# Sparse-board network: quarters of 64 samples from each block, psq work moved between engines

### What is the reference?

```python
wp = wfts @ ft_w.T + ft_b            # wfts, bfts: 1024 x 5120; ft_w: 257 x 5120
bp = bfts @ ft_w.T + ft_b
w, wpsqt = wp[:, :256], wp[:, 256:]
b, bpsqt = bp[:, :256], bp[:, 256:]
acc = stm * concat([w, b]) + (1 - stm) * concat([b, w])
x = clip(acc, 0, 1)
x = clip(x @ l1_w.T + l1_b, 0, 1)    # 512 -> 32
x = clip(x @ l2_w.T + l2_b, 0, 1)    # 32 -> 32
return x @ l3_w.T + l3_b + (wpsqt + bpsqt) * (stm - 0.5)
```

### What does the change do?

A quarter becomes 64 samples from each of the two blocks, in psq, the first layer and the output, so each output transfer has eight pieces of 64 samples. In the same diff the psq of slots 12 and 13 goes from TensorE to VectorE, the casts of slots 32 and 36 from VectorE to ScalarE, and the two `side` operations from VectorE to ScalarE; unit 0's psq has its own accumulator (in the space of `hidden0`), summed at slot 25 instead of 20; the flag is written ahead of the last psq and read behind it.

```diff
-ACT_CAST = {s for s in range(FIRST, SLOTS) if s % 2 == 1} | {24}
+ACT_CAST = {s for s in range(FIRST, SLOTS) if s % 2 == 1} | {24, 32, 36}
-PE_PAIRS = {3 * KS + 1: (0, 2), 15 * KS: (12,)}
+PE_PAIRS = {3 * KS + 1: (0, 2)}
+PSQ_SUM = 25
+        psq_first = hidden0.rearrange("p i n -> p (i n)").rearrange("p (k n) -> p k n", n=WIDE)
+        def samples_of(tile, q):
+            return tile.rearrange("p (b q n) -> p q b n", b=BLKS, q=QUARTERS)[:, q]
-        def dve_sides(dve):
+        def act_sides(act):
             for at in (0, BATCH):
-                nc.vector.tensor_scalar(side[:, at:at + UNIT], side[:, UNIT:BATCH], -1.0, 1.0,
-                                        ALU.mult, ALU.add).then_inc(sides_ready, 1)
+                nc.scalar.activation(side[:, at:at + UNIT], side[:, UNIT:BATCH], ACT.Identity, bias=ones[:, 0:1],
+                                     scale=-1.0).then_inc(sides_ready, 1)
+        def psq_sums(run):
+            return psq_first if run == 0 else psq_acc
...
-            return out[unit * UNIT:(unit + 1) * UNIT].rearrange("(q c) a -> q (c a)", q=QUARTERS)
+            return out[unit * UNIT:(unit + 1) * UNIT].rearrange("(b q c) a -> q b (c a)", b=BLKS, q=QUARTERS)
-                samples = psq[:, q * P:(q + 1) * P]
+                samples = samples_of(psq[:, :], q)
+            part = BLOCK // QUARTERS
             for i in (m, MT + m):
-                for q in range(b0 * QUARTERS // BLKS, b1 * QUARTERS // BLKS):
-                    done = nc.tensor.matmul(L1_BANK[quarter(q), :],
+                for q in range(QUARTERS):
+                    done = nc.tensor.matmul(L1_BANK[quarter(q), b0 * part:b1 * part],
                                             con[:, C_W1 + i * HID:C_W1 + (i + 1) * HID],
-                                            hidden0[:, i, q * P:(q + 1) * P], start=(begins and i == 0),
+                                            samples_of(hidden0[:, i, :], q)[:, b0:b1], start=(begins and i == 0),
                                             stop=(i == 2 * MT - 1), skip_group_check=True)
-            sp.dma_start(unit_rows(1), y_last[:, :]).then_inc(out_landed[1], 16)
+            sp.dma_start(unit_rows(1), y_last[:, :].rearrange("q (b c) -> q b c", b=BLKS)).then_inc(out_landed[1], 16)
...
+            act.wait_ge(ones_set, 4)
+            act.wait_ge(hidden0_ready[0], MT)
+            act_sides(act)
             act.wait_ge(y_done[0], 1)
...
-                if s == PER:
+                if s == PSQ_SUM:
...
+                if s == SLOTS - 1:
+                    dve.wait_ge(flag_sum_ready, 1)
+                    nc.vector.tensor_scalar(flag[:, :], FLAG_AT, 1.0, None, ALU.min).then_inc(flag_ready, 1)
                 if s not in PE_PSQ:
                     wait_landed(dve, s)
                     add_psq(s)
+                if s == SLOTS - 1:
+                    dve.wait_ge(flag_ready, 1)
+                    general = dve.value_load(flag[0:1, 0:1], min_val=0, max_val=1)
-            dve.wait_ge(flag_sum_ready, 1)
-            nc.vector.tensor_scalar(flag[:, :], FLAG_AT, 1.0, None, ALU.min).then_inc(flag_ready, 1)
             dve_hidden1(dve, 0)
-            dve.wait_ge(flag_ready, 1)
-            general = dve.value_load(flag[0:1, 0:1], min_val=0, max_val=1)
...
             dve_psq_sum(dve, 1, 1)
-            dve_sides(dve)
```

More of the change, by code:

```diff
@@ L344, in dve_mix_both, with dve_drain @@
             nc.vector.tensor_scalar(halves, halves, 0.0, 1.0, ALU.max, ALU.min).then_inc(hidden0_ready[1], 1)
-        def dve_drain(dve, phase, drained):
+        def psq_sums(run):
+            return psq_first if run == 0 else psq_acc
+        def dve_drain(dve, phase, drained, run):
             b = PSQ_BANKS[phase]
-            acc = psq_acc[:, 0].rearrange("p (b n) -> p b n", n=COLS)
+            acc = psq_sums(run)[:, 0].rearrange("p (b n) -> p b n", n=COLS)
             nc.vector.tensor_tensor(acc, bank[:, b:b + BLKS, :], acc, ALU.add).then_inc(drained, 1)
         def dve_psq_sum(dve, phase, run):
-            nc.vector.tensor_tensor(psq_acc[:, 0], psq_acc[:, 0], psq_acc[:, 1], ALU.add).then_inc(psq_step[run], 1)
+            acc = psq_sums(run)
+            nc.vector.tensor_tensor(acc[:, 0], acc[:, 0], acc[:, 1], ALU.add).then_inc(psq_step[run], 1)
             dve.wait_ge(psq_step[run], 1)
-            sides = psq_acc[:, 0].rearrange("p (b c n) -> p b c n", c=2, n=BLOCK)
-            total = psq_acc[:, 1, 0:UNIT].rearrange("p (b n) -> p b n", n=BLOCK)
+            sides = acc[:, 0].rearrange("p (b c n) -> p b c n", c=2, n=BLOCK)
+            total = acc[:, 1, 0:UNIT].rearrange("p (b n) -> p b n", n=BLOCK)
             nc.vector.scalar_tensor_tensor(total, sides[:, :, 0, :], psq_bias[:, 0:1], sides[:, :, 1, :],
@@ L361, in dve_psq_sum @@
             nc.vector.scalar_tensor_tensor(psq[:, :], side[:, phase * UNIT:(phase + 1) * UNIT], 0.5,
-                                           psq_acc[:, 1, 0:UNIT], ALU.subtract, ALU.mult).then_inc(psq_ready[run], 1)
+                                           acc[:, 1, 0:UNIT], ALU.subtract, ALU.mult).then_inc(psq_ready[run], 1)
         def dve_hidden1(dve, run):
@@ L571, in _ @@
                     act_black(act, 0, m, 0, BLKS, 2)
+                act.wait_ge(hidden0_ready[2], MT)
                 act.wait_ge(g_phase_done, 2)
+            act.wait_ge(ones_set, 4)
+            act.wait_ge(hidden0_ready[0], MT)
+            act_sides(act)
             act.wait_ge(y_done[0], 1)
@@ L575, in _ @@
             act.wait_ge(y_ready[0], 1)
-            act.dma_start(unit_rows(0), y[0:P:HID, :]).then_inc(out_landed[0], 16)
+            act.dma_start(unit_rows(0), y[0:P:HID, :].rearrange("q (b c) -> q b c", b=BLKS)).then_inc(out_landed[0], 16)
         @block.vector
@@ L595, in add_psq @@
                     before = KS * psq_before(s) + kk
-                    acc, weight = psq_acc[:, kk], con[:, C_WP + s % PER * KS + kk:C_WP + s % PER * KS + kk + 1]
+                    acc, weight = psq_sums(s // PER)[:, kk], con[:, C_WP + s % PER * KS + kk:C_WP + s % PER * KS + kk + 1]
                     if before >= KS:
@@ L660, in _ @@
                     dve.wait_ge(psq_added, KS * psq_before(s) - 1)
-                    dve_drain(dve, 0, psq_drained)
+                    dve_drain(dve, 0, psq_drained, 0)
                     dve.wait_ge(psq_drained, 1)
-                if s == PER:
+                if s == PSQ_SUM:
                     dve.wait_ge(side_landed, 16)
-                    dve.wait_ge(psq_added, KS * psq_before(s))
+                    dve.wait_ge(psq_added, KS * psq_before(PER))
                     dve.wait_ge(con_landed, 16)
@@ L670, in _ @@
                     dve_psq_sum(dve, 0, 0)
+                    dve.wait_ge(psq_ready[0], 1)
                 if s == LOW_SUM:
@@ L679, in _ @@
                         dve_mix(dve, 0, m, 0, BLKS, 0, m)
-                if s == PER:
-                    dve.wait_ge(psq_ready[0], 1)
+                if s == SLOTS - 1:
+                    dve.wait_ge(flag_sum_ready, 1)
+                    nc.vector.tensor_scalar(flag[:, :], FLAG_AT, 1.0, None, ALU.min).then_inc(flag_ready, 1)
                 if s not in PE_PSQ:
@@ L705, in _ @@
                     dve.wait_ge(g_zeroed, (2 * MT + BLKS + 1) * (phase + 1))
-                    dve_drain(dve, phase, g_drained)
+                    dve_drain(dve, phase, g_drained, 2)
                     dve.wait_ge(g_drained, phase + 1)
```

### What does the profiler show before the change?

How to read it: one execution, slowest core, us unless ns; L and a number is a source line. 1 busy time by engine, 2 the same in 40 slices (tenths; PEclk the granted TensorE clock), 3 DMA queues, 4 the chain that set the end, 5 groups by cost and what they waited for, 6 DMA issues and landing times.

```text
span 162.0 us, 2111 instructions
## 1 busy us (share of the span) xinstructions
PE 157.6 (97%) x797; PEld 125.1 (77%) x797; DVE 143.6 (89%) x160; ACT 120.7 (75%) x76; POOL 1.7 (1%) x9
## 2 busy tenths in 40 slices
PE   8799999999999999999999999999999999999993
PEld 2577688888888886888888888888888888788871
DVE  0559596999994999999999999999999999979992
ACT  3337698999999996989999999999595995400000
POOL 4000000000000000000000000000000000000000
PEclk9999999999999999999999999999999999999998
DMA  4999999999999996999999998799098800000000
GB/s 163 387 413 410 418 415 414 428 420 419 420 420 410 410 424 235 415 425 423 388 403 427 405 398 305 259 328 421 32 344 324 368 4 0 2 0 4 0 4 1
DMA packets 8955, 48.12 MB, mean 297 GB/s; under 512 B 1128, under 2 KB 1392, under 8 KB 4464
## 3 DMA queue, kind: packets, MB, share of 16 engines
q1 hardware_dynamic: 8504, 47.56, 73.5%
q10 hardware_dynamic: 440, 0.42, 0.8%
HBM read 47.97 MB, written 0.00 MB: 296 GB/s over the span
## 4 chain that ended last, share of the span: by engine, by line
DVE 33%; issue 18%; PE 1%; DVEq 0%
DVE psq_acc L602 12%; DVE x_cast L590 7%; DVE hidden L342 2%; DVE diff L338 2%; DVE black L339 2%; DVE psq_acc L354 2%; DVE hidden L344 1%; DVE psq_acc L358 1%; DVE diff L307 1%; DVE diff L311 1%; DVE hidden L313 1%; DVE hidden L315 1%; DVE psq L361 0%; DVE psq_acc L600 0%; PE bank L414 0%
## 5 line engine op out<-in xcount | busy, mean ns | idle before, releaser
L738 PE MATMUL bank<-x_cast,w_hi 128*128 128x512 f32 x320 | 100.2, 391 | 1.1 <-DVE x_cast L632 1.0
L738 PE MATMUL bank<-x_cast,w_lo 128*128 128x512 f32 x320 | 99.6, 389 | 0.0
L602 DVE SCALAR_TENSOR_TENSOR psq_acc<-raw,con,psq_acc 128x1024 f32<-128x1024 f32 x64 | 78.0, 1279 | 0.2 <-DMA raw<-x 0.2
L528 ACT ACTIVATE shared<-raw 128x4096 uint8<-128x4096 uint16 x20 | 72.3, 3617 | 0.2
L738 PEld LDWEIGHTS bank<-x_cast,w_hi 128*128 128x128 f32 x320 | 59.6, 188 | 15.6 <-issue 2.1
L738 PEld LDWEIGHTS bank<-x_cast,w_lo 128*128 128x128 f32 x320 | 60.1, 188 | 12.7
L535 ACT CAST x_cast<-raw 128x2048 fp32r<-128x2048 f32 x19 | 36.2, 1908 | 9.6 <-PE bank L738 6.8
L590 DVE CAST x_cast<-raw 128x2048 fp32r<-128x2048 f32 x16 | 19.5, 1221 | 0.8 <-DMA raw<-x 0.8
L582 DVE TENSOR_TENSOR w_lo<-raw,w_hi 128x1024 fp32r<-128x1024 f32 x8 | 9.8, 1221 | 4.9 <-ACT w_hi L519 4.9
L632 DVE CAST x_cast<-raw 128x1024 fp32r<-128x1024 f32 (+1 forms) x13 | 7.1, 567 | 7.7 <-DMA raw<-head 7.6
L574 ACT ACTIVATE shared<-bank,con 128x128 f32<-128x128 f32 x1 | 0.4, 367 | 17.7 <-PE bank L434 17.7
(11 more groups left out here) (54 smaller groups left out, 37.0 us busy)
## 6 DMA issues: line engine op xcount, KB each, us to landing
raw<-x SPq DMA_DIRECT2D x35, 1024.0 KB, 8.0
raw<-head SPq DMA_DIRECT2D x8, 512.0 KB, 8.6
raw<-w SPq DMA_DIRECT2D x8, 512.0 KB, 8.9
raw<-head SPq DMA_DIRECT2D x5, 256.0 KB, 5.2
side<-stm SPq DMA_DIRECT2D x1, 512.0 KB, 8.3
raw<-head SPq DMA_DIRECT2D x1, 384.0 KB, 3.9
raw<-head ACTq DMA_DIRECT2D x1, 256.0 KB, 4.1
con<-consts SPq DMA_DIRECT2D x1, 229.0 KB, 7.9
```

The lines of the kernel that those rows point to most:

```text
L528: nc.scalar.activation(low_bits[:, :, :], words.rearrange("p k (n h) -> p k n h", h=2)[:, :, :, 0], ACT.Copy, accum_out=low_sums[:, pair:p ...
L602: done = nc.vector.scalar_tensor_tensor(acc, x_raw[:, s % RING, kk], weight, acc, ALU.mult, ALU.add)
L738: return nc.tensor.matmul(bank[:, acc_bank(s // PER, m, b), :], (w_hi, w_lo)[part][:, tile_place(k), m * P:(m + 1) * P], x_cast[:, s % CAS ...
```

### What were the times without the change?

| what | value |
|---|---|
| median of 3 runs | 164.01 us (163.96 to 164.18) |
| the profiled execution: its own time, its span | 163.81 us, 162.0 us |
| busy PE / DVE / ACT | 157.6 / 143.6 / 120.7 us (97 / 89 / 75%) |
| start of 13 successive main matmuls, 151.92 to 154.64 us | 0.227 us apart |
| ACT's cast of slot 33 starts as PE ends slot 29 | 117.37 us |
| granted TensorE clock, mean | 0.997 |

### What was predicted before the run?

TensorE and VectorE were taken to end the kernel together. Mixing about 1.6 us sooner gives 1.6 us, or 1.1 us with a stall at slot 18; taking 1.4 us gives 162.6 us, range 161.9 to 163.5.

### What happened to the run time?

Change in run time: -0.7%.

The kernel after took 162.98 us (median of 14 runs, 162.79 to 163.95), the kernel before 164.08 us: a ratio of 0.993, 95% interval 0.9912 to 0.9947, so 1.1 us faster.

What follows compares the result with a forecast made beforehand.

Steps and rivals of the forecast that it cites:

- The tie: At the kernel's end, TensorE and VectorE finish together, so a gain needs both to come sooner.
- TensorE's saving: In TensorE's main work, losing 8 psq matmuls of 512 columns at 0.227 us saves about 1.8 us, ending near 153.2.
- The feared stall at slot 18: VectorE's cast would end near 72.6, TensorE want it near 71.9: a stall up to 0.7 us, leaving TensorE 1.1 us early.
- The place that was tight: Forecast at slot 18, where VectorE's late cast could stall TensorE by up to 0.7 us.
- VectorE's sum: VectorE's gains and losses: 4.87 us of additions absorbed, mixing from 146.0, fourth mix at 153.5, 1.6 us gained.
- two idle stretches: On VectorE just behind the added additions, 2.07 us for w_hi and 0.59 us for a load, absorbing part of 4.87 us.
- the 0.91 us ahead of the last sum: VectorE's wait at the end; reading the flag while an addition runs should take most of it.
- The moved casts: Two casts go to ScalarE, 1.14 us of VectorE's pace each, bringing VectorE to 0.2 us early at slot 36.
- The first layer: Last group as 8 matmuls of 64 columns instead of 4 of 128: may gain or lose 0.2 us.
- The smaller output pieces: At the output, eight pieces of half the length, priced at nothing.

### Why was the prediction right, and one term of it was not?

The forecast was 162.6 us (161.9 to 163.5), faster by 1.4 us; the time was 162.98 us, faster by 1.1 us.

The main cause: the eight psq matmuls of slots 12 and 13 left TensorE, whose stream sets the end, and VectorE took on their work without becoming the later engine. With these matmuls put back alone the kernel took 163.79 us, against 162.98 us, although VectorE then had four additions less. TensorE's loop from the first psq group to the last main matmul took 134.60 us before, 133.76 after and 134.56 with the matmuls put back. That is 0.84 us, and the new quarters of 64 samples give 0.17 us: 1.01 of the 1.1 us.

- **The tie was read rightly.** The prediction said that both engines end the kernel together and that both must come sooner. Moving the two slots' psq to VectorE and changing nothing else made the kernel slower, 165.61 us: VectorE came to its last sum 1.82 us later and ran the mixes of unit 1 back to back to the end.
- **The term that was mis-sized** is TensorE's saving, put at 8 x 0.227 = 1.8 us; it measured 0.80 us by the shift of the matmuls around the eight, which took 0.64 us together. The 0.227 us is the pace of main matmuls, which fill 128 rows of output; a psq matmul fills 32, and the eight go to four different groups of 32 partitions. In the trace four of them start together, at 62.02 us, and the other four at 62.26 us. Sixteen of them earlier in the kernel took 1.11 us, so each round of four adds about 0.235 us ((1.11 - 0.64) / 2), hardly more than one main matmul. The Trainium skill, "TensorEngine Tiling (Array Packing)", section Tiling Modes, lists 128x32 as four tiles that can run matmuls in parallel, and says that a change of the tiling mode drains the engine. The trace agrees with the first: as an estimate by that page four at once would be 8 x 0.227 / 4 = 0.45 us. Two rounds at the measured 0.235 us are 0.47 us. Nearly all of the remaining 0.33 us lies at the two ends of the eight: ahead of them two main matmuls took 0.55 us (61.47 to 62.02) and behind them 0.57 us (62.58 to 63.15) instead of 0.45, and the first main matmul started 0.32 us after the second round, not 0.235. That a switch of the mode is the reason is not shown.
- **The feared stall at slot 18 did not come.** The prediction put VectorE's cast of slot 18 two us later, ending at 72.6 us, and TensorE at that slot 1.8 us earlier, so that TensorE might wait up to 0.7 us. The cast ended at 72.6 us, as forecast, but TensorE began the slot only at 73.25 us, in a trace that started 0.5 us late and with a saving of 0.8 us. It had no wait for a cast of VectorE's regular loop.
- **The number came near in part by luck.** The forecast took a middle value between a gain with the stall (1.1 us) and one without (1.6 us). What lowered the gain was the smaller saving, not the stall, and the 0.17 us of the first layer, priced at nothing, came on top.
- **The place that was tight is slot 20, and the prediction gave no price to what eased it.** With the two slots' psq moved alone, the sum of unit 0's psq stood ahead of the cast of slot 20; TensorE sat idle 1.33 us for that cast, and its loop took 135.45 us, longer than before. The change moves this sum to slot 25; the prediction named the move but had no term for it in its sum. In the kernel after, slot 20's cast started at 77.33 us and TensorE began the slot at 80.51 us. As an estimate, the sum's 2.95 us (90.51 to 93.46 us, where it now stands) ahead of the cast would let the cast, 1.22 us long, end at 81.5 us, and TensorE would wait about 1 us, nearly as much as the whole change gains. No run undid this move alone.
- **VectorE's sum held in its parts, and lost one.** The prediction let two idle stretches, 2.07 and 0.59 us, take up part of the four additions, and they were filled; the 0.91 us ahead of the last sum vanished when the flag was read while an addition ran. But the mixes of unit 1 started at 146.63 us and not at 146.0: VectorE waited 1.10 us for ScalarE at the sum of the low bits. ScalarE had got two more casts, and its checks ended later. This cost nothing in this trace, since the last three mixes then waited for TensorE (starts 2.72 us apart, where back to back they are 2.51 apart). It would have capped a larger saving: as an estimate, three mixes of 2.51 us from 146.63 us put the fourth at 154.2 us, 0.9 us earlier than before and not the 1.6 us forecast.
- **The moved casts were needed.** With the casts of slots 32 and 36 back on VectorE the kernel took 163.86 us, and the mixes ran back to back: VectorE was the late engine again. The `side` operations and the reading of the flag were not undone one by one; their 0.76 and 0.91 us are gone from VectorE's timeline, but what each is worth in time is not shown.
- **The first layer was priced at nothing, within 0.2 us either way;** it gave 0.17 us. The last group is eight matmuls of 64 columns over all four quarters. It took 0.43 us, against 0.63 us before for four of 128 columns over two quarters. The stretch from the fourth mix to VectorE's last operation was 4.92 us in two kernels with old quarters and 4.75 or 4.74 us in four with new ones. The smaller output pieces cost nothing that shows: from the issue of the last transfer to the end of the span it was about 1.6 us in both kernels (160.38 to 162.0 us before, 159.84 to 161.5 us after, to a tenth).

In the chain before, the last first-layer group is this row (the trace lists each of the four matmuls twice):

```profile
157.73 0.63 PE bank L414 x8
```

### What carries over to other kernels?

Price a matmul that leaves a stream by how far it shifts the matmuls around it in the trace, not by the pace of other matmuls with as many columns: here those that write different groups of 32 partitions ran four side by side. When two engines arrive together, work moved from one to the other gains nothing until the receiver has been relieved, at the end and at every place on the way where the giver waits for it; here the same move was 1.4 to 1.7 us slower alone and 0.8 us faster with the rest. A sub-0.2 us effect is lost in the time of a whole run, but shows in the length of the one stretch that it touches, over several traces.

### What did the hardware show that was not expected?

Eight 128x512 bf16 matmuls into 32-partition groups lasted 0.64 us together, each of them shown as about 0.39 us. Splitting four 128-column matmuls over two groups into eight 64-column ones over four shortened the group from 0.63 to 0.43 us, so doubling the instructions did not eat the gain.

ScalarE's idle time did not take up the two casts that it was given. Before, it waited 1.73 us each for TensorE to free a cast buffer ahead of slots 33 and 35; after, it waits 1.71 us each ahead of slots 32 and 36. So the waits stayed, and the last check of low bits ended 3.29 us later, most of two casts of 1.92 us each. One such wait and the last check, in its timeline before:

```profile
117.37 1.92 ACT L535 CAST x_cast<-raw 128x2048 fp32r<-128x2048 f32 x1 [1.73 <-PE bank L738]
...
133.79 0.18 ACT L528 ACTIVATION_READ_ACCUMULATOR shared<-raw 128x1 f32 x1
```

and after:

```profile
113.40 1.92 ACT L547 CAST x_cast<-raw 128x2048 fp32r<-128x2048 f32 x1 [1.71 <-PE bank L754]
...
137.07 0.19 ACT L540 ACTIVATION_READ_ACCUMULATOR shared<-raw 128x1 f32 x1
```

The last check ended at 137.26 us; before, the same read ended at 133.97 us.
